# Paged attention on one core: value rows of tokens half a page apart, keys ordered by half page

## The chip, the cores and the metric

The kernel runs on one core of a Trainium2 chip. Its engines are TensorE (PE; its weight loads are shown apart as PEld), VectorE (DVE), ScalarE (ACT), GpSimd (POOL) and SyncE (SP, which issues most DMAs). The metric is the device time of one execution in microseconds, as the median of several runs.

## The reference

`x` is (32, 32, 512): 32 batches of 32 tokens. A first block (an S4-like long convolution, then causal grouped attention) is added to `x`; the second block, which the change concerns, is a paged attention followed by a linear layer with LoRA:

```python
q = rope(rmsnorm(x @ Wq.T))            # 32 heads of 128 per token
k = rope(rmsnorm(x @ Wk.T)); v = x @ Wv.T   # 8 key/value heads of 128
kc = k_cache[block_table].reshape(B, 512, 8, 128)   # 16 pages of 32 tokens
vc = v_cache[block_table].reshape(B, 512, 8, 128)
k_all = concat([kc, k], axis=1); v_all = concat([vc, v], axis=1)   # 544 keys
valid = concat([arange(512) < cache_len, ones(32)])
probs = softmax(where(valid, q @ k_all.T / sqrt(128), -1e30))
o = probs @ v_all                      # 4 query heads share a key head
x = x + ffn(o @ Wo.T)
```

The softmax sum does not depend on the order of the 544 keys, so long as scores, mask and values use the same one.

## The kernel before

The program is a chain of blocks: convolution, first attention, the second block's projections (`cached_qkv`, with transposes at L1185), `cached_attention`, and `output_ffn`. Only `cached_attention` and what it reads are touched.

It goes through 32 batches, two per turn of its loop (`slot` 0 and 1), and in each through 8 key/value heads; `i` counts the 16 heads of a turn. A head serves 4 query heads of 32 tokens, so it has 128 query rows. What each engine does per head, in the order that is written out by hand in its `body`:

- ACT and DVE split the head's keys (128 x 544) into a high and a low fp32r part, `k_hi` (L1412) and `k_lo` (L1501); in the profile these tiles show as `wo_hi` and `wo_lo`, whose memory they share. The keys lie in SBUF as page, head, token. Head 0 of a batch is not split.
- PE computes the scores (`scores`): for heads 1 to 7 in three fp32r passes (L457 to L459), in two parts of 288 and 256 columns (`ENDS`, `MIDDLES`), each of which lies in one PSUM bank; for head 0 directly from the keys in plain f32 (L1562). A plain f32 product shows as two MATMULs and two LDWEIGHTS in the profile.
- DVE masks the scores and finds their minimum (L1512), ACT takes the exponent and its sum (L1417), DVE normalises (L1521).
- Three heads later, PE transposes the 512 cached columns of the probabilities in four pieces of 128 (`transposes`, L1581); the probabilities are the stationary operand. ACT copies the result out of PSUM (L1425).
- Four heads later, PE multiplies the values with the turned probabilities (`values`, L1602). Every fourth head, ACT gathers the new tokens' probabilities of four heads (L1435), PE turns them (L1587), and at the end of a batch adds their values (L1609). ACT then copies the batch's outputs out (L1234).

The value cache is gathered by POOL with two indirect DMAs a batch (L1364); a gathered row holds `RUN` = 2 tokens, neighbours in their page, so that partition p has tokens 2p and 2p + 1 (of 256) side by side. The transposes therefore take every second column, once the even and once the odd ones. SP loads 16 key pages, the new keys and the queries of a batch (L887, L903, L904) as soon as the splits of the batch that used that half of the buffers are done. Semaphores are waited on by count; PE issues strictly in the written order: scores of head i, transposes of head i - 3, values of head i - 4.

Of the kernel before, what the change touches and what calls it, by code (L numbers as in the profile page):

```python
# [15 lines left out]
F32 = mybir.dt.float32  # L16
F32R = mybir.dt.float32r
I32 = mybir.dt.int32
ALU = mybir.AluOpType
# [3 lines left out]
P = 128  # L23
B, S, E = 32, 32, 512
# [9 lines left out]
RUN = 2  # L34
GATHERS = CACHE // (P * RUN)
KEYS = CACHE + S
SCALE = float(D) ** -0.5
THETA = 10000.0
EPS = 1e-6
# [41 lines left out]
def constants():  # L81
    c = np.zeros((P, C_COLS), np.float32)
    p = np.arange(P)
    c[:, C_ID:C_ID + P] = np.eye(P)
    steps = np.concatenate([np.arange(I_STEPS) * J_STEPS, np.arange(I_STEPS) * J_STEPS, np.arange(J_STEPS), [1, 1]])
    c[:, C_LSTEP:C_LSTEP + ANG] = steps
    c[:, C_SHIFT:C_SHIFT + I_STEPS] = 0.25
    c[:64, C_SHIFT + 2 * I_STEPS:C_SHIFT + ANG - 2] = 0.25
    c[:, C_SHIFT + ANG - 2] = 0.25
    c[:64, C_RE] = 1  # L90
    c[64:, C_IM] = 1
    c[:, C_LPOS:C_LPOS + EC] = p[:, None] + P * np.arange(EC)
    c[:, C_INVF:C_INVF + D // 2] = np.float32(1.0) / np.float32(THETA) ** (np.arange(0, D, 2, dtype=np.float32) / np.float32(D))
    c[:, C_SPOS] = p % S
    c[:, C_CAUSAL:C_CAUSAL + S] = np.where(np.arange(S)[None, :] <= (p % S)[:, None], 0.0, -BIG)
    c[:, C_KEYPOS:C_KEYPOS + CACHE] = np.arange(CACHE)
    c[:, C_KEYPOS + CACHE:C_PART] = -BIG
    c[:, C_PART] = p
    per_page = PSIZE // RUN
    c[:, C_RUNPAGE:C_RUNPAGE + NPP] = np.arange(NPP)[None, :] % (P // per_page) == (p // per_page)[:, None]  # L100
    c[:, C_RUNPOS] = p % per_page
    return c
# [1140 lines left out]
def cached_attention(nc, io, cst, x_res, wo, tables):  # L1243
# [5 lines left out]
    with ExitStack() as ctx:  # L1249
# [64 lines left out]
        MIDDLES = (slice(LONG, KEYS), slice(0, SHORT))  # L1314
        FROM = (E - LONG, E + KEYS - LONG)
        score_at = lambda n, part: p_score[:, FROM[n] + part.start:FROM[n] + part.stop]
        half_heads = lambda a, slot, n: a[:, slot, n * HQ * S // 2:(n + 1) * HQ * S // 2]

        QUERY_AT = {1: slice(P, HQ * S // 2), HK // 2: slice(HQ * S // 2, HQ * S)}
# [79 lines left out]
        @block.scalar  # L1399
        def _(act):  # L1400
            def split_hi(m, i):
                r = m * RB + i
                slot, k = i // HK, i % HK
                if k == 0:
                    return
                if k == 1:
                    act.wait_ge(kq_in[slot], LOADS * m + LOADS)
                if not (isinstance(r, int) and r < 2):
                    act.wait_ge(scores_done, r - 1)
                if k in QUERY_AT:  # L1410
                    nc.scalar.activation(q_hi[:, slot, QUERY_AT[k]], queries[:, slot, QUERY_AT[k]], ACT.Copy).then_inc(q_hi_ready, 1)
                nc.scalar.activation(k_hi[:, i % 2, :].rearrange("p (n s) -> p n s", s=S), keys[slot][:, :, k, :], ACT.Copy).then_inc(k_hi_ready, 1)  # L1412

            def exponent(m, i):
                r = m * RB + i
                act.wait_ge(masked, r + 1)
                nc.scalar.activation(probs[:, i % 8, :], probs[:, i % 8, :], ACT.Exp, bias=low[:, i % 4:i % 4 + 1],  # L1417
                                     scale=-1.0, accum_out=total[:, i % 4:i % 4 + 1]).then_inc(exp_done, 1)

            def take_turned(m, i):  # L1420
                r = m * RB + i
                act.wait_ge(turned, r + 1)
                if not (isinstance(r, int) and r < 2):
                    act.wait_ge(val_done, r - 1)
                nc.scalar.activation(probs_t[:, i % 2, :, :], p_turn[:, :, :], ACT.Copy).then_inc(turned_taken, 1)  # L1425

            def gather_new(m, i):

                if i % NEW == NEW - 1:
                    q = i // NEW  # L1430
                    n = m * QUADS + q
                    act.wait_ge(probs_ready, m * RB + i + 1)
                    if not (isinstance(n, int) and n < 2):
                        act.wait_ge(new_turned, n - 1)
                    nc.scalar.activation(probs_n[:, q % 2, :, :], probs[:, q % 2 * NEW:(q % 2 + 1) * NEW, CACHE:KEYS],  # L1435
                                         ACT.Copy).then_inc(new_gathered, 1)

            def take_turned_new(m, q):
                n = m * QUADS + q
                act.wait_ge(new_turned, n + 1)  # L1440
                if not (isinstance(n, int) and n < 2):
                    act.wait_ge(new_done, 2 * m + q // 2)
                nc.scalar.activation(probs_nt[:, q % 2, :], p_val[:, 0, (2 + q % 2) * P:(3 + q % 2) * P], ACT.Copy).then_inc(new_taken, 1)

            def take_values(m, slot):
                if not (isinstance(m, int) and m == 0):
                    act.wait_ge(out_stored[slot], 32 * m)
                wo.take_values(nc, act, outs, slot, 2 * m + slot)

            def late(m, i):  # L1450
                take_turned(m, i)
                if i % NEW == NEW - 1:
                    take_turned_new(m, i // NEW)

            def later(m, i):
                if i % HK == HK - 1:
                    take_values(m, i // HK)

            def body(m, first):
                for i in range(RB):  # L1460
                    split_hi(m, i)
                    step_of(m, i - 4, first, gather_new)
                    step_of(m, i - 5, first, late)
                    step_of(m, i - 2, first, exponent)
                    step_of(m, i - 6, first, later)

            body(0, True)
            _loop(act, 1, B // 2, lambda m: body(m, False))
            for i in range(RB, RB + 6):
                if i - 4 < RB:  # L1470
                    gather_new(LAST, i - 4)
                if i - 5 < RB:
                    late(LAST, i - 5)
                if i - 2 < RB:
                    exponent(LAST, i - 2)
                if i - 6 < RB - 1:
                    later(LAST, i - 6)
                if RB < i <= RB + G:
                    act.wait_ge(wo_in, 16)
                    nc.scalar.activation(wo.hi[:, 0, i - RB - 1, :], wo.raw[:, 0, i - RB - 1, :], ACT.Copy).then_inc(wo_hi_ready, 1)  # L1480

        @block.vector
        def _(v):
# [8 lines left out]
            def split_lo(m, i):  # L1492
                slot, k = i // HK, i % HK
                if k == 0:
                    return
                if k in QUERY_AT:
                    v.wait_ge(q_hi_ready, 4 * m + 2 * slot + (1 if k == 1 else 2))
                    v.tensor_tensor(q_lo[:, slot, QUERY_AT[k]], queries[:, slot, QUERY_AT[k]],
                                    q_hi[:, slot, QUERY_AT[k]].bitcast(F32), ALU.subtract).then_inc(q_lo_ready, 1)
                v.wait_ge(k_hi_ready, splits_to(m, i))  # L1500
                v.tensor_tensor(k_lo[:, i % 2, :].rearrange("p (n s) -> p n s", s=S), keys[slot][:, :, k, :],  # L1501
                                k_hi[:, i % 2, :].rearrange("p (n s) -> p n s", s=S).bitcast(F32), ALU.subtract).then_inc(k_lo_ready, 1)

            def mask_scores(m, i):
                r = m * RB + i
# [42 lines left out]
        def _(pe):  # L1548
            def scores(m, i):
# [5 lines left out]
                else:  # L1555
                    if k in QUERY_AT:
                        pe.wait_ge(q_lo_ready, 4 * m + 2 * slot + (1 if k == 1 else 2))
                    pe.wait_ge(k_lo_ready, splits_to(m, i))

                def product(part):  # L1560
                    if k == 0:
                        return pe.matmul(score_at(i % 2, part), queries[:, slot, 0:P],  # L1562
                                         keys[slot][:, part.start // S:part.stop // S, 0, :], start=True, stop=True)
                    return three_pass(pe, score_at(i % 2, part), q_hi[:, slot, k * P:(k + 1) * P], q_lo[:, slot, k * P:(k + 1) * P],
                                      k_hi[:, i % 2, part], k_lo[:, i % 2, part], True, True)

# [8 lines left out]
            def transposes(m, i):  # L1575
# [2 lines left out]
                if not (isinstance(r, int) and r < 1):  # L1578
                    pe.wait_ge(turned_taken, r)
                for n in range(4):  # L1580
                    mm = pe.transpose(p_turn[:, n, :], probs[:, i % 8, n // RUN * P * RUN + n % RUN:(n // RUN + 1) * P * RUN:RUN], ident)  # L1581
                mm.then_inc(turned, 1)
                if i % NEW == NEW - 1:

# [285 lines left out]
def layouts(inputs):  # L1870

    def lay(a):
        return np.ascontiguousarray(a)
# [18 lines left out]
        "q_norm": lay(inputs["L0_cond2_q_norm_w"]),  # L1892
        "k_norm": lay(inputs["L0_cond2_k_norm_w"]),
        "k_pages": lay(np.asarray(inputs["L0_cond2_k_cache"]).transpose(0, 3, 2, 1).reshape(PAGES, D, HK * PSIZE)),
        "v_pages": lay(np.asarray(inputs["L0_cond2_v_cache"]).reshape(PAGES, PSIZE, HK * D)),
        "w_o_t": lay(np.asarray(inputs["L0_cond2_Wo"]).T),
        "lora_a": lay(np.asarray(inputs["L0_ffn_lora_A"]).reshape(LORA_N * RANK, E)),
        "lora_b_t": lay(np.asarray(inputs["L0_ffn_lora_B"]).transpose(0, 2, 1).reshape(LORA_N * RANK, E)),
# [43 lines left out]
```

## Time and profile before

| | |
|---|---|
| time, median of 3 runs | 1679.98 us |
| lowest and highest run | 1676.84 and 1681.23 us |
| span of the profiled execution | 1678.2 us |
| PE, DVE, ACT busy | 1620.1, 1112.6, 943.8 us |
| mean granted TensorE clock | 0.995 of full speed |

The span goes from the first to the last instruction of the profiled execution; the profile gives no other time of that execution, and the runs were timed apart from it. Busy times are sums over the whole program, whose blocks have different limits; the attention lies roughly between 860 and 1450 us. Matmuls are pipelined, so the durations shown for successive ones overlap: how fast PE goes is read from the times at which they start.

### The profile page before, as it was taken

What the parts mean: (1) busy time and instruction counts of PE and PEld (TensorE: products, weight loads), DVE (VectorE), ACT (ScalarE), POOL (GpSimd) and SP (SyncE); (2) the same over time, 40 slices, a digit from 0 to 9 for tenths busy, and PEclk for the clock granted to TensorE, in tenths of its full rate; (3) what the DMA queues carried; (4) which work ended last, traced back from release to release, by engine and by line L of the source; (5) the groups of instructions that cost most, each with busy time, mean ns of one, the idle gap of its engine ahead of it and who ended that gap; (6) DMA issues with size and microseconds to landing.
All of it is one profiled execution on the core that took longest, in us unless ns stands there. A gap on an engine that the chain in (4) does not pass through costs nothing. (4 is left out here: it accounts for less than half of the span.)

```text
span 1678.2 us, 34103 instructions
## 1 busy us (share of the span) xinstructions
PE 1620.1 (97%) x10792; PEld 1416.9 (84%) x10792; DVE 1112.6 (66%) x2941; ACT 943.8 (56%) x2392; POOL 284.7 (17%) x306
## 2 busy tenths in 40 slices
PE   2899999999999999999979999999999999999998
PEld 2787888888888788888869999999999999977777
DVE  8404543454446657777768888888888888864443
ACT  3224223232322257667668999999999999822221
POOL 1000000000000146556521111111111111022210
PEclk9999999999999999999989999999999999999999
DMA  6621222201210333433568999999999999595401
GB/s 232 209 90 48 70 70 69 69 19 50 69 63 26 144 118 109 132 118 122 160 233 266 302 301 291 315 301 293 300 308 307 284 309 305 182 319 143 122 13 50
DMA packets 230095, 290.69 MB, mean 173 GB/s; under 512 B 17658, under 2 KB 181914, under 8 KB 221850
## 3 DMA queue, kind: packets, MB, share of 16 engines
q1 hardware_dynamic: 220826, 222.90, 42.3%
q0 software_dynamic: 9216, 67.11, 11.7%
q8 instruction: 30, 0.49, 0.1%
q14 instruction: 23, 0.19, 0.0%
HBM read 237.44 MB, written 50.41 MB: 172 GB/s over the span
## 5 line engine op out<-in xcount | busy, mean ns | idle before, releaser
L1602 PE MATMUL p_val<-probs_t,vals 128*128 128x128 f32 x2048 | 271.0, 275 | 1.6 <-DMA vals<-in_v_pages,rows_now 1.6
L1602 PEld LDWEIGHTS p_val<-probs_t,vals 128*128 128x128 f32 x2048 | 251.5, 193 | 1.8 <-DMA vals<-in_v_pages,rows_now 1.8
L1512 DVE CUSTOM_DVE_ANT_0 probs<-p_score,mask 128x544 f32<-128x544 f32 x256 | 184.4, 720 | 58.8 <-issue 53.6
L1417 ACT ACTIVATE probs<-probs,low 128x544 f32<-128x544 f32 x256 | 190.1, 743 | 0.3 <-DVE low L1512 0.3
L1581 PE MATMUL p_turn<-cst,probs 128*128 128x128 f32 x1024 | 166.3, 285 | 0.1
L1412 ACT ACTIVATE wo_hi<-keys 128x544 fp32r<-128x544 f32 x224 | 145.6, 650 | 31.6 <-PE p_score L459 30.1
L1501 DVE TENSOR_TENSOR wo_lo<-keys,wo_hi 128x544 fp32r<-128x544 f32 x224 | 161.8, 722 | 0.7 <-ACT wo_hi L1412 0.7
L457 PE MATMUL p_tile<-w_hi,y_hi 128*128 128x512 f32 x384 | 156.7, 408 | 2.4 <-PEq L470 2.4
L1425 ACT ACTIVATE probs_t<-p_turn 128x512 f32<-128x512 f32 x256 | 149.0, 582 | 9.3 <-PE p_turn L1581 9.2
L457 PE MATMUL p_score<-wo_hi,q_hi 128*128 128x288 f32 x448 | 149.4, 333 | 1.9 <-DVE low L1512 1.0
L1071 POOL TENSOR_TENSOR w_lo<-w_raw,w_hi 128x512 fp32r<-128x512 f32 x44 | 57.8, 1318 | 549.1 <-DVE w_hi L1109 532.7
L459 PE MATMUL p_tile<-w_hi,y_lo 128*128 128x512 f32 x384 | 150.4, 392 | 0.0
L458 PE MATMUL p_tile<-w_lo,y_hi 128*128 128x512 f32 x384 | 149.7, 390 | 0.0
L1581 PEld LDWEIGHTS p_turn<-cst,probs 128*128 128x128 f32 x1024 | 145.1, 206 | 2.2 <-issue 0.7
L1521 DVE TENSOR_SCALAR probs<-probs,inverse 128x544 f32<-128x544 f32 x256 | 128.9, 503 | 9.1
L459 PE MATMUL p_score<-wo_hi,q_lo 128*128 128x288 f32 x448 | 129.6, 289 | 0.0
L458 PE MATMUL p_score<-wo_lo,q_hi 128*128 128x288 f32 x448 | 129.2, 288 | 0.0
L1050 ACT ACTIVATE squared<-p_tile 128x128 f32<-128x128 f32 x320 | 84.0, 277 | 76.1 <-PE p_tile L459 76.0
L457 PE MATMUL p_proj<-y_hi,w_hi 128*128 128x512 f32 x320 | 126.4, 395 | 0.2 <-DVE w_lo L696 0.2
L458 PE MATMUL p_proj<-y_lo,w_hi 128*128 128x512 f32 x320 | 124.7, 390 | 0.0
L459 PE MATMUL p_proj<-y_hi,w_lo 128*128 128x512 f32 x320 | 124.5, 389 | 0.0
L1081 POOL TENSOR_TENSOR part_a<-part_a,part_b 128x512 f32<-128x512 f32 x80 | 103.2, 1290 | 99.0 <-DVE part_b L1151 96.9
(218 smaller groups left out, 3541.6 us busy)
## 6 DMA issues: line engine op xcount, KB each, us to landing
keys<-in_k_pages SPq DMA_DIRECT2D x512, 128.0 KB
qk_new<-x_res SPq DMA_DIRECT2D x80, 256.0 KB, 2.2
x_res<-qk_new SPq DMA_DIRECT2D x32, 512.0 KB
o_new<-x_res SPq DMA_DIRECT2D x32, 512.0 KB, 7.9
w_raw<-in_w_vkq_t SPq DMA_DIRECT2D x12, 1024.0 KB, 5.7
w_raw<-in_w_qkv_t SPq DMA_DIRECT2D x10, 1024.0 KB, 8.5
toep<-kpad SPq DMA_DIRECT2D x32, 256.0 KB, 4.2
w_raw<-in_w_dense_t SPq DMA_DIRECT2D x8, 1024.0 KB, 5.4
```

Source lines behind the costliest of these rows:

```text
L457: pe.matmul(out, a_hi, b_hi, start=start, stop=False)
L458: pe.matmul(out, a_hi, b_lo, start=False, stop=False)
L459: return pe.matmul(out, a_lo, b_hi, start=False, stop=stop)
L1081: nc.gpsimd.tensor_tensor(part_a[:, i % 4, :, :], part_a[:, i % 4, :, :], part_b[:, i % 4, :, :], ALU.add).then_inc(rotated, 1)
L1412: nc.scalar.activation(k_hi[:, i % 2, :].rearrange("p (n s) -> p n s", s=S), keys[slot][:, :, k, :], ACT.Copy).then_inc(k_hi_ready, 1)
L1417: nc.scalar.activation(probs[:, i % 8, :], probs[:, i % 8, :], ACT.Exp, bias=low[:, i % 4:i % 4 + 1], scale=-1.0, accum_out=total[:, i % 4 ...
L1425: nc.scalar.activation(probs_t[:, i % 2, :, :], p_turn[:, :, :], ACT.Copy).then_inc(turned_taken, 1)
L1501: v.tensor_tensor(k_lo[:, i % 2, :].rearrange("p (n s) -> p n s", s=S), keys[slot][:, :, k, :], k_hi[:, i % 2, :].rearrange("p (n s) -> p ...
L1512: v.tensor_tensor_reduce(out=probs[:, i % 8, :], in0=score_at(i % 2, slice(0, KEYS)), in1=mask[:, i // HK, :], scale=1.0, scalar=3e38, op0 ...
L1521: v.tensor_scalar(probs[:, i % 8, :], probs[:, i % 8, :], inverse[:, i % 4:i % 4 + 1], None, ALU.mult).then_inc(probs_ready, 1)
L1581: mm = pe.transpose(p_turn[:, n, :], probs[:, i % 8, n // RUN * P * RUN + n % RUN:(n // RUN + 1) * P * RUN:RUN], ident)
L1602: mm = pe.matmul(p_val[:, h, half * P:(half + 1) * P], vals[:, slot, c // RUN, c % RUN * HK * D + k * D:c % RUN * HK * D + (k + 1) * D], p ...
```

## The change

The value pages are laid out so that a gathered row holds two tokens that are half a page (16 tokens) apart. The keys' order follows: when split, they are written as the first halves of all 17 pages (16 cached and the new tokens; 272 columns, `RUN_KEYS`) and then the second halves. The table of key positions for the mask is put into the same order. A transpose then takes 128 neighbouring columns. The gather of the new tokens' probabilities takes two runs of 16 per head where it took one of 32. Head 0, which reads the keys raw, needs one access pattern for each half: its first part of 288 columns becomes a product of 272 columns (17 first halves) and one of 16 (the second half of page 0), and its second part one of 256 (16 second halves).

```diff
+RUN_KEYS = KEYS // RUN
...
-    c[:, C_KEYPOS:C_KEYPOS + CACHE] = np.arange(CACHE)
-    c[:, C_KEYPOS + CACHE:C_PART] = -BIG
+    key_pos = np.full((RUN, NPP + 1, PSIZE // RUN), -BIG, np.float32)
+    key_pos[:, :NPP] = np.arange(CACHE).reshape(NPP, RUN, PSIZE // RUN).transpose(1, 0, 2)
+    c[:, C_KEYPOS:C_PART] = key_pos.reshape(1, KEYS)
...
+        in_runs = lambda a: a.rearrange("p (r n c) -> p r n c", r=RUN, c=PSIZE // RUN)
+        of_head = lambda a, k: a[:, :, k, :].rearrange("p n (r c) -> p r n c", r=RUN)
...
-                nc.scalar.activation(k_hi[:, i % 2, :].rearrange("p (n s) -> p n s", s=S), keys[slot][:, :, k, :], ACT.Copy).then_inc(k_hi_ready, 1)
+                nc.scalar.activation(in_runs(k_hi[:, i % 2, :]), of_head(keys[slot], k), ACT.Copy).then_inc(k_hi_ready, 1)
...
-                    nc.scalar.activation(probs_n[:, q % 2, :, :], probs[:, q % 2 * NEW:(q % 2 + 1) * NEW, CACHE:KEYS],
+                    new = probs[:, q % 2 * NEW:(q % 2 + 1) * NEW, :].rearrange("p h (r n) -> p h r n", r=RUN)[:, :, :, CACHE // RUN:RUN_KEYS]
+                    nc.scalar.activation(probs_n[:, q % 2, :, :].rearrange("p h (r c) -> p h r c", r=RUN), new,
                                          ACT.Copy).then_inc(new_gathered, 1)
...
-                v.tensor_tensor(k_lo[:, i % 2, :].rearrange("p (n s) -> p n s", s=S), keys[slot][:, :, k, :],
-                                k_hi[:, i % 2, :].rearrange("p (n s) -> p n s", s=S).bitcast(F32), ALU.subtract).then_inc(k_lo_ready, 1)
+                v.tensor_tensor(in_runs(k_lo[:, i % 2, :]), of_head(keys[slot], k),
+                                in_runs(k_hi[:, i % 2, :]).bitcast(F32), ALU.subtract).then_inc(k_lo_ready, 1)
...
+                def raw_product(part, pages, run):
+                    at = slice(run * PSIZE // RUN, (run + 1) * PSIZE // RUN)
+                    return pe.matmul(score_at(0, part), queries[:, slot, 0:P], keys[slot][:, pages, 0, at], start=True, stop=True)
+
                 def product(part):
+                    if k == 0 and part is end:
+                        raw_product(slice(0, RUN_KEYS), slice(0, NPP + 1), 0)
+                        return raw_product(slice(RUN_KEYS, LONG), slice(0, 1), 1)
                     if k == 0:
-                        return pe.matmul(score_at(i % 2, part), queries[:, slot, 0:P],
-                                         keys[slot][:, part.start // S:part.stop // S, 0, :], start=True, stop=True)
+                        return raw_product(part, slice(1, NPP + 1), 1)
...
-                    mm = pe.transpose(p_turn[:, n, :], probs[:, i % 8, n // RUN * P * RUN + n % RUN:(n // RUN + 1) * P * RUN:RUN], ident)
+                    at = n % RUN * RUN_KEYS + n // RUN * P
+                    mm = pe.transpose(p_turn[:, n, :], probs[:, i % 8, at:at + P], ident)
...
-        "v_pages": lay(np.asarray(inputs["L0_cond2_v_cache"]).reshape(PAGES, PSIZE, HK * D)),
+        "v_pages": lay(np.asarray(inputs["L0_cond2_v_cache"]).reshape(PAGES, RUN, PSIZE // RUN, HK * D).transpose(0, 2, 1, 3).reshape(PAGES, PSIZE, HK * D)),
```

## Rows read from the trace of the kernel before

**Rows 1.** The page: busy time by engine; the span in 40 slices, tenths.
```profile
PE 1620.1 (97%) x10792; PEld 1416.9 (84%) x10792; DVE 1112.6 (66%) x2941; ACT 943.8 (56%) x2392; POOL 284.7 (17%) x306
...
PE   2899999999999999999979999999999999999998
...
ACT  3224223232322257667668999999999999822221
...
DMA  6621222201210333433568999999999999595401
```

**Rows 2.** Table by stretch, attention: us, busy us (instructions) by engine, clock, DMA, GB/s.
```profile
900.00:1440.00 540.00, 540.00 (x4728) 528.56 (x4727) 478.12 (x1461) 492.50 (x1110) 75.83 (x145) 1.00 0.94 302
```

**Rows 3.** Waits, 900 to 1430 us: who waited for whom, total us, times, longest.
```profile
POOL pool_carrier L1369 <- PE p_val L1602: 430.1, 28, 15.5
DVE probs L1512 <- issue: 45.0, 81, 0.8
ACT wo_hi L1412 <- PE p_score L459: 25.1, 57, 0.8
```

**Rows 4.** One line, L1234: duration ns min/median/max, first and last start us.
```profile
L1234 ACT ACTIVATE x_res<-p_val x30: 1028/1028/1028, 895.0 to 1431.8; 128x1024 f32<-128x1024 f32 x30
```

**Rows 5.** Groups by line and form, whole span: busy us, mean ns, idle before.
```profile
L1602 PE MATMUL p_val<-probs_t,vals 128*128 128x128 f32 x2048 | 271.0, 275 | 1.6 <-DMA vals<-in_v_pages,rows_now 1.6
L1602 PEld LDWEIGHTS p_val<-probs_t,vals 128*128 128x128 f32 x2048 | 251.5, 193 | 1.8 <-DMA vals<-in_v_pages,rows_now 1.8
L1581 PE MATMUL p_turn<-cst,probs 128*128 128x128 f32 x1024 | 166.3, 285 | 0.1
...
L1581 PEld LDWEIGHTS p_turn<-cst,probs 128*128 128x128 f32 x1024 | 145.1, 206 | 2.2 <-issue 0.7
...
L1185 PE MATMUL p_turn<-cst,part_a 128*128 128x128 f32 x320 | 48.2, 274 | 3.8 <-POOL part_a L1081 3.8
...
L1185 PEld LDWEIGHTS p_turn<-cst,part_a 128*128 128x128 f32 x320 | 39.8, 140 | 14.0 <-POOL part_a L1081 4.3
```

**Rows 6.** Timeline of PE, 1013 to 1019 us: start us, us from first start to last end.
```profile
1014.80 1.08 PE L1562 MATMUL p_score<-keys,x_res 128*128 128x288 f32 x4
1015.72 0.63 PE L1581 MATMUL p_turn<-cst,probs 128*128 128x128 f32 x4
1016.18 1.06 PE L1602 MATMUL p_val<-probs_t,vals 128*128 128x128 f32 x8
...
1017.71 0.29 PE L459 MATMUL p_score<-wo_hi,q_lo 128*128 128x256 f32 x1
1017.83 0.64 PE L1581 MATMUL p_turn<-cst,probs 128*128 128x128 f32 x4
1018.31 0.94 PE L1602 MATMUL p_val<-probs_t,vals 128*128 128x128 f32 x7
```

**Rows 7.** Groups by line and form: weight loads of 128 and of 32 columns.
```profile
L1562 PEld LDWEIGHTS p_score<-keys,x_res 128*128 128x128 f32 x128 | 22.7, 197 | 9.2 <-DMA keys<-in_k_pages 3.6 <-issue 2.0
...
L790 PEld LDWEIGHTS p_score<-q_t,k_t 128*32 128x32 f32 x512 | 13.0, 109 | 6.4 <-issue 5.3 <-ACT k_t L619 1.1
```

**Rows 8.** Groups, PE, 1470 to 1640 us: moving operand of 16 runs of 32.
```profile
L457 PE MATMUL p_out<-o_hi,wo_hi 128*128 128x512 f32 x224 | 89.9, 401 | 0.0
```

**Rows 9.** Groups, PE, 1655 to 1675 us: the same, moving operand of one run.
```profile
L457 PE MATMUL p_out<-o_hi,wo_hi 128*128 128x512 f32 x29 | 11.3, 389 | 0.0
```

**Rows 10.** Groups by line and form: splits on ACT and DVE.
```profile
L1501 DVE TENSOR_TENSOR wo_lo<-keys,wo_hi 128x544 fp32r<-128x544 f32 x224 | 161.8, 722 | 0.7 <-ACT wo_hi L1412 0.7
...
L1412 ACT ACTIVATE wo_hi<-keys 128x544 fp32r<-128x544 f32 x224 | 145.6, 650 | 31.6 <-PE p_score L459 30.1 <-PE p_score L1562 1.1
...
L745 DVE TENSOR_TENSOR y_lo<-x_res,y_hi 128x512 fp32r<-128x512 f32 x8 | 5.5, 686 | 0.1
L400 DVE TENSOR_TENSOR y_lo<-keys,y_hi 128x512 fp32r<-128x512 f32 x8 | 5.4, 674 | 0.9 <-ACT y_hi L320 0.9
L646 ACT ACTIVATE y_hi<-x_res 128x512 fp32r<-128x512 f32 x8 | 5.1, 633 | 15.7 <-DVE x_res L683 15.7
L320 ACT ACTIVATE y_hi<-keys 128x512 fp32r<-128x512 f32 x8 | 5.0, 625 | 13.7 <-DVE keys L394 13.7
```

## The prediction

> **What bounds the kernel now.** I read the page first. TensorE (PE) is busy 97% of the span and is full in nearly every slice; the paged attention is the stretch in which ScalarE (ACT) and the DMA are near their limits too [rows 1]. The change touches only that stage, so the question is whether PE still sets its pace there. The table by stretch, for 900 to 1440 us, says yes: PE is busy 540.0 of 540.0 us at granted clock 1.00 (the 2.4 GHz level), against 492.5 for ACT (91%) and 478.1 for VectorE (DVE, 89%); the DMA is at 0.94 [rows 2]. A busy PE could still be a PE with stretched instructions, so I read the waits next. No engine waits long for the DMA in this stage, PE does not appear among the waiters, and ACT waits 25.1 us for PE's score matmuls, 57 times [rows 3]. PE is late, the others wait for it. The chain of waits on the page ends in the last stage alone and says nothing on the attention.
>
> The pace: the copy of a batch's outputs (L1234) runs 30 times between 895.0 and 1431.8 us, 536.8 / 29 = 18.51 us a batch, or 2.31 us a head [rows 4]. So what counts is time from the start of one PE instruction to the start of the next, which I call a step. A nanosecond of step saved or added per head is worth 256 ns.
>
> **The transposes.** Each head has four (L1581), whose stationary operand is the head's probabilities with a column step of 2; afterwards the step is 1. Another line, L1185, does four transposes of the same shape and type from plain columns, so this trace holds the comparison. From the start of the first to the end of the fourth, L1581 takes 166.3 / 256 = 650 ns and L1185 48.2 / 80 = 602 ns [rows 5]. Taking off one mean duration (285 and 274) and dividing by the three steps inside, a step is 122 ns at step 2 and 109 ns at step 1. The weight load tells why: 206 ns with step 2, 140 ns plain, 66 ns longer [rows 5]. In the timeline a usual group starts at 1017.83 and the value matmuls follow at 1018.31: 480 ns for four steps, 120 each. Behind the long first-head matmuls, where the loads had time to run ahead, the group takes 1015.72 to 1016.18 = 460 ns, although the columns are just as strided [rows 6]. So the pace of the usual group is set by its weight loads, and a shorter load should show.
>
> I take 12 ns (121 less 109) for all four steps, the last one included, under which the plain load of the values waits: 48 ns in each of 7 x 32 = 224 usual heads, and 460 - 4 x 109 = 24 to 28 ns in the 32 first heads. 224 x 48 = 10.75 us and 32 x 28 = 0.90 us: **11.6 us less**. Upper bound: 48 ns and a further 2 ns at the step before the group, everywhere, 12.8 us. Lower bound, if the mechanism holds: the pace of the value matmuls, also from plain columns, is (1060 - 275) / 7 = 112 ns [rows 5, 6]; then 4 x (120 - 112) = 32 ns in 224 heads and 12 ns in 32, 7.6 us.
>
> The Trainium skill speaks against this. Its page "Advanced Engine Details and Errata", section "Memory Cachelines", gives SBUF lines of 16 bytes and says that two hits on a line are enough to hide the memory's latency. A step of two 4-byte columns leaves two hits a line, so by that rule these transposes lose nothing to the stride and would gain nothing. The trace of before disagrees (206 against 140 ns), and I go by it; the rule's outcome is the first rival.
>
> **The first head of a batch, scored raw.** It is computed with plain f32 matmuls straight from the keys, and each f32 product is two PE instructions, each with its own weight load. Now there are two products, of 288 and 256 columns: four instructions, from 1014.80 to 1015.72 = 920 ns [rows 6]. Scaled by 544 x 2 columns that is 0.85 ns a column, so the columns bound them and the loads hide. Afterwards there are three: 272, 16 and 256 columns. The columns are the same in number; the new product brings two instructions of 16 columns, and under them two loads of 128 columns that have nothing to hide behind: the second one's own, and that of the 256-column product. What such a load costs as a step: one of 32 columns takes 109 ns and one of 128 columns 193 (values) to 197 ns (these matmuls) [rows 5, 7]: 84 ns for 96 columns, 0.87 ns a column, 112 ns for 128; the value matmuls, which run at 112 ns, agree. So the three products take 920 - 32 x 0.85 + 2 x 112 = 1117 ns, **197 ns more** a batch, times 32 = **6.3 us more**. Bounds: nothing, if the short instructions cost their columns alone; and 2 x 197 - 27 = 367 ns, 11.7 us in all, if each whole load is exposed.
>
> **Reads in runs of 16.** The keys were read in runs of 32 columns and are now read in runs of 16. For PE at one column per clock, short runs cost something: in the output stage the matmul from 16 runs of 32 takes 401 ns, the same one from a single run 389 [rows 8, 9], 0.75 ns a run. The raw products have 17, 1 and 16 runs where they had 9 and 8, so 2 x 17 x 0.75 = 26 ns a batch, 0.8 us; but their pace is 0.85 ns a column, two clocks, which gives the read time to hide, so I take nothing and keep the 0.8 us for the range. For ACT and DVE the nearest rows have still shorter runs: L320 reads 512 elements in runs of 4 in 625 ns, L646 the same from one run in 633; on DVE L400 takes 674 and L745 686 [rows 10]. So the key splits (L1412, L1501) and the gather of the new keys (L1435), which change from 32 to 16, cost nothing. If that cover failed: ACT has 9% of 18.51 us, 1.6 us a batch, free, so each of the seven splits may grow by 0.23 us before PE has to wait, DVE's by 0.28.
>
> **What moves nothing.** The mask's positions and the order of tokens in the value pages are other contents of the same tables; the gathers keep their count, rows and bytes, and no DMA, wait or queue order is added. Behind the longer raw head, the waits for its scores come 0.2 us later once a batch, with ACT and DVE idle for about a tenth of the time.
>
> **Sum.** -11.6 + 6.3 = -5.3 us. The profiled span is 1678.2 us, the runs shown have a median of 1679.98, so 1.8 us lie around the span; the change is inside it. 1680.0 - 5.3 = **1674.7 us**, 0.32% less. About 0.3%, 5.0 us, is what a measurement of this kernel can tell from no change, so the forecast sits at that line. With its bounds (7.6 to 12.8 off, about 5 to 7 on) its own range is 1672 to 1679.
>
> **Rivals.**
> 1. *The stride is not what the transposes pay for.* Step stays 120 ns; only the added product remains: 1680.0 + 6.3 = **1686.3**, slower. It decides the sign once a head saves less than 6.3 / 256 = 25 ns, half of what I count on. For it: plain loads of the values take 193 ns [rows 5], so not every plain load is a short one, and L1185 may owe its 140 ns to something else. The skill's rule above is on this side too. Against it: the 460 ns group, and that L1185 is the same operation. 8 in 100.
> 2. *The small product is nearly free*, its weights (the same queries) being loaded ahead: 1680.0 - 11.6 + 0 = **1668.4**; half free gives 1671.5. For it: loads overlap matmuls everywhere in this trace. Against it: the value matmuls at 112 ns, not the 109 of the transposes, look bound by loads. 12 in 100.
> 3. *The small product costs a whole exposed load twice*: 1680.0 - 11.6 + 11.7 = **1680.1**, no change. For it: nothing but the lack of a row with so few columns behind a full load. 8 in 100.
> 4. *Another engine takes PE's place.* DMA at 0.94, ACT at 0.91: if transfers lengthen at a faster pace, they keep 18.51 us and the gain is lost: **1680**, or up to 1683 with the raw head's delay. Against it: 18.51 - 0.17 us still leaves ACT at 92%. 7 in 100.
>
> The forecast has the other 65 in 100. It falls on either side of 1675, somewhat more often below. **Faster** by over 0.3%: 0.37 of the forecast's 0.65 and rival 2's 0.12, together 0.49. **Slower**: rival 1 and a little of 4, 0.10. **Within 0.3%**: 0.41. The range 1668.5 to 1682 leaves out rival 1, half of rival 2 and the ends of the runs' own spread.
>
> **What the profile after would show.** Right: the weight load of the transposes near 140 ns and their group of four near 602 ns instead of 650; six raw instructions in place of four and about 1.12 us from the first to the transposes behind; 18.51 us a batch down to about 18.34; PE still busy without a gap; splits on ACT and DVE at 650 and 722 ns. Wrong: loads still at 206 ns (rival 1); a raw head near 0.9 or 1.3 us (rivals 2, 3); PE waiting for keys, values, masks or splits in this stage (rival 4); a 16-run read that lengthens the raw 256- and 272-column matmuls by tens of ns or more.

## The result, and the profile after

The changed kernel takes 1675.02 us (median of 11 runs, 1674.12 to 1676.63) against 1678.74 us for the kernel before (11 runs, 1676.84 to 1681.23). The ratio is 0.9978, with a 95% interval of 0.9970 to 0.9986: 3.7 us less, between 2.4 and 5.0. That is a gain, and less than the 0.3% at which the prediction drew its line. The profiled execution has a span of 1674.4 us.

The groups by line and form of the kernel after, whole span (busy us, mean ns, idle before), to set beside [rows 5, 7, 10]:

```profile
L1506 DVE TENSOR_TENSOR wo_lo<-keys,wo_hi 128x544 fp32r<-128x544 f32 x224 | 161.9, 723 | 0.7 <-ACT wo_hi L1416 0.7
L1593 PE MATMUL p_turn<-cst,probs 128*128 128x128 f32 x1024 | 154.9, 274 | 0.5 <-ACT probs_t L1429 0.5
L1416 ACT ACTIVATE wo_hi<-keys 128x544 fp32r<-128x544 f32 x224 | 145.9, 651 | 24.0 <-PE p_score L461 17.6 <-PE p_score L1567 6.4
L1593 PEld LDWEIGHTS p_turn<-cst,probs 128*128 128x128 f32 x1024 | 120.0, 141 | 4.2 <-issue 0.7 <-DVE probs L1526 0.4
L1567 PEld LDWEIGHTS p_score<-keys,x_res 128*128 128x128 f32 x192 | 29.7, 196 | 8.2 <-DMA keys<-in_k_pages 3.7 <-issue 1.8
...
L1440 ACT ACTIVATE probs_n<-probs 128x128 f32<-128x128 f32 x64 | 18.7, 293 | 0.0
```

The weight load of the transposes (L1593, formerly L1581) is down from 206 to 141 ns, and a group of four, from the first start to the last end, from 650 to 154.9 / 256 = 605 ns. The splits of the keys, which now read runs of 16, take 651 and 723 ns where they took 650 and 722.

The timeline of PE after, at the same place in a batch as [rows 6] (start us, us to the last end):

```profile
1014.85 1.28 PE L1567 MATMUL p_score<-keys,x_res 128*128 128x272 f32 x6
1015.97 0.60 PE L1593 MATMUL p_turn<-cst,probs 128*128 128x128 f32 x4
1016.41 1.06 PE L1614 MATMUL p_val<-probs_t,vals 128*128 128x128 f32 x8
...
1018.06 0.60 PE L1593 MATMUL p_turn<-cst,probs 128*128 128x128 f32 x4
1018.49 1.06 PE L1614 MATMUL p_val<-probs_t,vals 128*128 128x128 f32 x8
```

From the first transpose to the values it is 0.43 to 0.44 us, where it was 0.48 in a usual head and 0.46 behind the raw head. The raw head has six instructions and takes 1015.97 - 1014.85 = 1.12 us instead of 0.92. The pace of the stage, from the copies of the outputs (L1236, formerly L1234), and the table of 900 to 1440 us, beside [rows 4] and [rows 2]:

```profile
L1236 ACT ACTIVATE x_res<-p_val x30: 1027/1029/1029, 896.1 to 1428.4; 128x1024 f32<-128x1024 f32 x30
```
```profile
900.00:1440.00 540.00, 540.00 (x4822) 527.63 (x4822) 485.35 (x1472) 496.87 (x1119) 94.48 (x145) 1.00 0.94 305
```

(1428.4 - 896.1) / 29 = 18.355 us a batch, 0.155 less than 18.51. PE is still busy without a gap, ACT and DVE are slightly fuller, and the DMA share is as before.

Adding up the steps of PE (start to next start) over the 25 batches from the fifth on shows where the time went. The columns stand for the kernels before and after and for three of the experiments below:

```
us a batch                  before   after    e1       e3       e6
raw first head               0.919   1.116   0.919    0.919    0.919
transposes (8 groups)        3.861   3.485   3.491    3.486    3.486
values of cached tokens      6.755   6.780   6.776    6.775    6.754
scores of heads 1 to 7       5.869   5.869   5.878    5.879    5.897
new tokens (L1587, L1609)    1.103   1.103   1.103    1.103    1.104
batch                       18.507  18.353  18.167   18.163   18.160
```

The transposes give 0.376 us, the raw head takes 0.197 back, and the values take another 0.025, which was in no term of the prediction.

### The profile page after: what moved, and what is told of

Its sections match the earlier page's. It is cut to its first block and busy times, and to the rows that moved or that the text cites. A ratio compares the mean times of both kernels' runs of the same rounds, so it can differ in the third digit from the quotient of the medians.

```text
span 1674.4 us, 34231 instructions
## 1 busy us (share of the span) xinstructions
PE 1616.6 (97%) x10856; PEld 1412.0 (84%) x10856; DVE 1115.7 (67%) x2941; ACT 944.4 (56%) x2392; POOL 304.5 (18%) x306
## 3 DMA queue, kind: packets, MB, share of 16 engines
q0 software_dynamic: 9216, 67.11, 11.5%
## 5 line engine op out<-in xcount | busy, mean ns | idle before, releaser
L1593 PE MATMUL p_turn<-cst,probs 128*128 128x128 f32 x1024 | 154.9, 274 | 0.5 <-ACT probs_t L1429 0.5
L1593 PEld LDWEIGHTS p_turn<-cst,probs 128*128 128x128 f32 x1024 | 120.0, 141 | 4.2 <-issue 0.7
```

Of the source, the lines that this page charges most:

```text
L1593: mm = pe.transpose(p_turn[:, n, :], probs[:, i % 8, at:at + P], ident)
```

## The experiments

**e1: the transposes alone.** The kernel before; values meet the probabilities of other tokens.

```diff
-mm = pe.transpose(p_turn[:, n, :], probs[:, i % 8, n // RUN * P * RUN + n % RUN:(n // RUN + 1) * P * RUN:RUN], ident)
+mm = pe.transpose(p_turn[:, n, :], probs[:, i % 8, n * P:(n + 1) * P], ident)
```

> The kernel before, with its four transposes per head reading neighbouring columns (0 to 127, 128 to 255, ...) and nothing else changed; so the values are multiplied with the probabilities of other tokens than their own, and the output differs. Theory (the strided weight load sets the step of the transposes, PE sets the pace): weight load near 140 ns, group of four near 605 ns instead of 650, 18.51 us a batch down to about 18.14, and 10.5 to 11.6 us off the time of before: ratio 0.993 to 0.994. Rival (another engine or a wait takes over once PE gets faster, which is why the whole change gained 3.7 us and not 5.3): a batch stays above 18.25 us, under 8 us off, ratio over 0.995.

Measured: 1669.56 us against 1679.72, ratio 0.9936 (0.9923 to 0.9950), so 10.7 us less, between 8.4 and 12.9. Groups by line and form of e1, and its output copies:

```profile
L1581 PE MATMUL p_turn<-cst,probs 128*128 128x128 f32 x1024 | 154.8, 274 | 0.7 <-ACT probs_t L1425 0.7
L1581 PEld LDWEIGHTS p_turn<-cst,probs 128*128 128x128 f32 x1024 | 120.4, 141 | 4.4 <-issue 0.9 <-DVE probs L1521 0.4
```
```profile
L1234 ACT ACTIVATE x_res<-p_val x30: 1027/1027/1027, 895.7 to 1422.5; 128x1024 f32<-128x1024 f32 x30
```

18.17 us a batch. Nothing but the column step was touched, and the load fell from 206 to 141 ns: the stride is the cause. The rival, that another engine holds the pace above 18.25 us, falls.

**e2: the rest alone.** The changed kernel with the transposes put back to the line removed in e1; tokens are mixed up.

> The changed kernel, with only the transposes put back to every second column (so that they mix up tokens, and the output differs). What is left of the change is the raw head in three products and the reads in runs of 16. Theory (two exposed weight loads, 196 ns a batch): 18.70 us a batch, 6.3 us slower than before, ratio 1.0035 to 1.004. Rival (the short product is hidden or nearly free in the flow of the pipeline, and the gain of the transposes fell short): under 2.5 us slower, ratio under 1.0015.

Measured: 1685.46 us, ratio 1.0033 (1.0021 to 1.0045), 5.5 us more. Its copies (L1236) give (1418.5 - 895.2) / 28 = 18.69 us a batch:

```profile
L1236 ACT ACTIVATE x_res<-p_val x29: 1028/1029/1029, 895.2 to 1418.5; 128x1024 f32<-128x1024 f32 x29
```

So the raw head in three products is paid in full, with or without the faster transposes. The two halves of the change add up: -10.7 and +5.5, each with an interval of some 2 us to either side, make -5.2, against -3.7 for both, whose interval reaches to -5.0; in steady batches -0.34 and +0.18 make -0.16, against -0.155.

**e3: two boxes.** The changed kernel with its raw scores 16 columns further on in PSUM, so that each half of the keys is one product. The whole computation is kept.

```diff
+        RAW_FROM = E - RUN_KEYS
+        raw_at = lambda part: p_score[:, RAW_FROM + part.start:RAW_FROM + part.stop]
...
-in0=score_at(i % 2, slice(0, KEYS)), in1=mask[:, i // HK, :],
+in0=raw_at(slice(0, KEYS)) if i % HK == 0 else score_at(i % 2, slice(0, KEYS)), in1=mask[:, i // HK, :],
...
+return pe.matmul(raw_at(slice(run * RUN_KEYS, (run + 1) * RUN_KEYS)), queries[:, slot, 0:P], keys[slot][:, :, 0, at], start=True, stop=True)
...
-                    if k == 0 and part is end:
-                        raw_product(slice(0, RUN_KEYS), slice(0, NPP + 1), 0)
-                        return raw_product(slice(RUN_KEYS, LONG), slice(0, 1), 1)
                     if k == 0:
-                        return raw_product(part, slice(1, NPP + 1), 1)
+                        return raw_product(0 if part is end else 1)
```

> The changed kernel, with the raw head in two products of 272 columns, one for each half of all pages: its scores start 16 columns later in PSUM, so that the border between the halves falls on the border between two banks. The whole computation is kept. Theory (the product of 16 columns costs 197 ns a batch, runs of 16 cost nothing): raw head back to about 0.92 us, 18.16 us a batch, about 10 to 11 us faster than before, ratio 0.9935 to 0.994. Rival (the third product is not what the raw head pays, short runs are): raw head stays over 1.05 us, and the time stays near that of the changed kernel, ratio 0.997 to 0.998.

Measured: 1669.90 us, ratio 0.9938 (0.9925 to 0.9952), 10.4 us less than before. Timeline of PE in e3:

```profile
1016.46 1.08 PE L1569 MATMUL p_score<-keys,x_res 128*128 128x272 f32 x4
1017.38 0.60 PE L1593 MATMUL p_turn<-cst,probs 128*128 128x128 f32 x4
```

Two products take 0.92 us again, though each reads 17 runs of 16: the runs cost nothing, the small product cost the 197 ns. This version keeps what the transposes gain.

**e5: three products, none small.** e3 with the first 272 columns cut into 144 and 128 (9 and 8 pages), so that there are six instructions again, as in the changed kernel.

```diff
+                    if k == 0 and part is end:
+                        raw_product(0, 0, 9)
+                        return raw_product(0, 9, NPP + 1)
```

> The version with two boxes, with its first box of 272 columns cut into two products of 144 and 128: three products and six instructions again, as in the changed kernel, but none so short that a weight load could not hide behind it. Theory (the small product costs because two loads of 128 columns, 112 ns each, have only 16 columns to hide behind): raw head about 0.93 us, a batch about 18.17 us, within 0.5 us of the version with two boxes, ratio 0.9935 to 0.9945. Rival (every further product costs about 196 ns, whatever its width): raw head 1.12 us, 18.36 us a batch, ratio about 0.9975.

Measured: 1669.44 us, ratio 0.9942 (0.9926 to 0.9957). Timeline of PE in e5, first line for the raw head:

```profile
1013.24 1.09 PE L1570 MATMUL p_score<-keys,x_res 128*128 128x144 f32 x6
1014.17 0.60 PE L1596 MATMUL p_turn<-cst,probs 128*128 128x128 f32 x4
```

Six instructions in 0.93 us, against 1.12 in the changed kernel. So it is not the number of products that costs, but the small width of one. That the time goes into weight loads is read from the trace of the changed kernel, for the raw head that starts at 1014.85, from the loads that begin under the two instructions of 16 columns and the first of 256:

```profile
1015.32 0.19 PEld L1567 LDWEIGHTS p_score<-keys,x_res 128*128 128x128 f32 x1
1015.43 0.19 PEld L1567 LDWEIGHTS p_score<-keys,x_res 128*128 128x128 f32 x1
1015.54 0.19 PEld L1567 LDWEIGHTS p_score<-keys,x_res 128*128 128x128 f32 x1
```

They start 0.11 us apart, the pace of the value matmuls' loads, and the six instructions step by 232, 229, 29, 111, 299 and 216 ns: the two small ones and the first of 256 columns hold what is lost.

**e4: a step of four.** The kernel before with `probs[:, i % 8, n:n + 4 * P:4]` in the transposes; the output differs.

> The kernel before, with transposes that take every fourth column instead of every second (columns n, n+4, ...; the output differs). If the weight load pays for each 16-byte line that it opens (twice as many as at step 2): load well over 206 ns, and the step of a transpose some 190 to 250 ns, so 70 to 130 us slower. If it pays a fixed price for any stride: load 206 ns, step 120, time of before. If two hits on a line are enough and one is not: the same as the first, but then step 2 should have been free, which it was not.

One run took 1682.81 us. Groups by line and form of e4:

```profile
L1581 PE MATMUL p_turn<-cst,probs 128*128 128x128 f32 x1024 | 167.3, 286 | 0.1
L1581 PEld LDWEIGHTS p_turn<-cst,probs 128*128 128x128 f32 x1024 | 146.0, 208 | 2.1 <-issue 0.5
```

The load takes 208 ns, within 1% of the 206 at step 2, and a batch (1434.4 - 896.9) / 29 = 18.53 us, 0.02 more than before. A step of 4 costs what a step of 2 costs; of the three steps tried only 1 is cheaper. Of the 16-byte lines that the Trainium skill gives (page "Advanced Engine Details and Errata", section "Memory Cachelines"), a step of 4 opens twice as many as a step of 2. The price does not go by them.

**e6: the output copy in halves.** e3, with the copy of a batch's outputs from PSUM cut in two, so that the next batch's first head waits for the first half before its values and the third head for the second; `to` and `taken` are the outputs and the PSUM columns of the copy, arranged as before.

```diff
-nc.scalar.activation(outs..., self.p_val[:, :, 0:2 * P]..., ACT.Copy).then_inc(self.out_ready, 1)
+nc.scalar.activation(to[:, :, 0:2], taken[:, :, 0:2], ACT.Copy).then_inc(self.half_ready, 1)
+nc.scalar.activation(to[:, :, 2:4], taken[:, :, 2:4], ACT.Copy).then_inc(self.out_ready, 1)
...
-                if k == 0 and not (isinstance(n, int) and n < 1):
-                    pe.wait_ge(out_ready, 2 * m + slot)
+                if k in (0, 2) and not (isinstance(n, int) and n < 1):
+                    pe.wait_ge(wo.half_ready if k == 0 else out_ready, 2 * m + slot)
```

> The version with two boxes, and the copy of a batch's outputs out of PSUM in two halves: the values of a batch's first head wait for the first half only, those of the third head for the second. Theory (since the change, the first head's values wait some 25 ns a batch for that copy): the 25 ns go, 18.163 us a batch becomes about 18.138, 0.8 us in all; against before a ratio of 0.993 to 0.994, which the time alone can't tell from the version with two boxes. Rival (the 25 ns belong to the instruction and not to the wait): 18.16 us a batch; or the copy's second start on ScalarE, 0.2 us more a batch, delays PE: above 18.17.

Measured: 1668.29 us, ratio 0.9942 (0.9928 to 0.9956). The 25 ns (21 in e3) sit in one place. In the timeline of e3, ACT's copy, the PE groups around a batch's end, and the weight loads (PEld) of the first of them behind the copy:

```profile
1007.92 1.03 ACT L1236 ACTIVATE x_res<-p_val 128x1024 f32<-128x1024 f32 x1
```
```profile
1007.12 0.73 PE L1621 MATMUL p_val<-probs_nt,vals_new 32*128 32x128 f32 x16
...
1009.00 0.97 PEld L1614 LDWEIGHTS p_val<-probs_t,vals 128*128 128x128 f32 x8
1009.08 1.08 PE L1614 MATMUL p_val<-probs_t,vals 128*128 128x128 f32 x8
...
1011.18 1.06 PE L1614 MATMUL p_val<-probs_t,vals 128*128 128x128 f32 x8
```

The group behind the copy takes 1.08 us, every other one 1.06. Its loads start 0.05 us behind the copy's end (1007.92 + 1.03 = 1008.95). In e6 it takes 1.06 there too, and the loads start 0.46 us behind the end of the first half:

```profile
1002.60 0.60 ACT L1239 ACTIVATE x_res<-p_val 128x512 f32<-128x512 f32 x1
```
```profile
1001.81 0.73 PE L1624 MATMUL p_val<-probs_nt,vals_new 32*128 32x128 f32 x16
...
1003.66 0.97 PEld L1617 LDWEIGHTS p_val<-probs_t,vals 128*128 128x128 f32 x8
1003.77 1.06 PE L1617 MATMUL p_val<-probs_t,vals 128*128 128x128 f32 x8
```

So the wait belonged to the copy, as the theory said; but the batch shortens by 3 ns only, since the scores take 0.018 us longer (the table above). The prize did not come, and why the scores lengthened stays open.

**e7 and e8: second profiles of the kernels after and before**, unchanged.

> The changed kernel once more, for a second profile. Theory (the 0.8 us that the first two batches of the stage took longer than before come from where the stretch at half clock falls at the stage's start, which differs from execution to execution): 18.35 us a batch as in the first profile, but first two batches other than 24.87 and 20.49 us, by up to a microsecond either way. Rival (the change itself makes the start slower): 24.9 and 20.5 us again.

> The kernel before once more, for a second profile. Theory (chance at the stage's start): 18.51 us a batch as in the first profile, first two batches other than 24.29 and 20.27 us. Rival: 24.3 and 20.3 us again, and the 0.8 us belong to the change.

They took 1674.14 and 1678.36 us, one run each. First the start of the raw scores of the first batch, and the transposes before them, in the first profile after; then that start and the output copies, e7 and then e8:

```profile
857.14 0.66 PE L1187 MATMUL p_turn<-cst,part_a 128*128 128x128 f32 x4 [2.54 <-POOL part_a L1083]
859.38 2.52 PE L1567 MATMUL p_score<-keys,x_res 128*128 128x272 f32 x6 [1.59 <-PEq L927]
```

```profile
859.03 2.53 PE L1567 MATMUL p_score<-keys,x_res 128*128 128x272 f32 x6 [1.59 <-PEq L927]
```
```profile
L1236 ACT ACTIVATE x_res<-p_val x30: 1027/1029/1029, 894.0 to 1426.3; 128x1024 f32<-128x1024 f32 x30
```
```profile
858.06 2.15 PE L1562 MATMUL p_score<-keys,x_res 128*128 128x288 f32 x4 [1.59 <-PEq L925]
```
```profile
L1234 ACT ACTIVATE x_res<-p_val x30: 1028/1028/1028, 893.9 to 1430.1; 128x1024 f32<-128x1024 f32 x30
```

The changed kernel's pace repeats, 18.355 us a batch. The kernel before has 18.49 where it had 18.51: its transposes take 3.841 us a batch, 0.020 less, because one of the eight groups, at 0.50 us in the first profile, takes 0.48 like the others. So against e8 the transposes gain 0.356 us and the whole change 0.13.

The start of the changed kernel does not repeat: from the first raw scores to the first copy it is 35.0 us in e7 and 36.7 in the first profile (896.1 less 859.38). In the kernel before it is 35.8 in both profiles, and the first two batches take 24.21 and 20.39 us in e8 where they took 24.29 and 20.27; so e8's theory, that they would differ, missed. The rival, that the change slows the start, is not borne out, since e7's start is shorter than either of the kernel before; the start of the changed kernel is good for 1.7 us of chance.

## Why the prediction was right

The time fell into the range, with the sign of the sum, and the places were those named. The range, 1668.5 to 1682, would have held no change too; what bears the prediction out is that its two main terms were found each by itself. That 1675.02 came within 0.4 us of 1674.7 is luck: the base was 1.2 us too high (1679.98 of 3 runs, 1678.74 of 11), the gain 1.6 us too large (5.3 against 3.7), and the two nearly cancel.

- *Transposes, 11.6 us less.* By steps 0.376 x 32 = 12.0 us less against the first profile of before and 0.356 x 32 = 11.4 against e8; by time alone 10.7 (e1). The load is 141 ns, where L1185's was 140, and the step 109 as taken, in all four.
- *Raw head, 197 ns a batch, 6.3 us more.* By steps 0.197 us, 6.3 us; by time 5.5 (e2). That it is the small product, e3 and e5 show; that it is its exposed loads, which rested on a price per loaded column, the loads 0.11 us apart bear out. Rivals 2 and 3 (nearly free, or twice a whole load) fall.
- *Reads in runs of 16, nothing.* Shown by e3 for PE; 651 and 723 ns for ACT and DVE, and 293 for the gather (L1440) as before. The cover that the prediction held ready for DVE's splits is 0.30 us each (11.5% of 18.51, by seven) and not 0.28; nothing hung on it.
- *The rule of the Trainium skill, and rival 1.* By the Trainium skill's page "Advanced Engine Details and Errata", section "Memory Cachelines", the transposes would have stayed as they were. The runs disagree: 141 ns for a step of 1, 206 for 2, and 208 for 4, at which each line is hit once.
- *What moves nothing* was short of one wait. The prediction named ACT as the engine to watch (rival 4) and reckoned by its share of time, where what ended up late was one chain: the new tokens' values, then the copy of 1.03 us, then the first values of the next batch. Before, it had just fitted: those values' first load starts 0.05 us behind the copy's end before and after, but 2 ns behind the start of the last transpose before and 30 ns after. It takes 25 ns a batch, 0.8 us.

With that term the sum by steps is -12.0 + 6.3 + 0.8 = -4.9 us, or -4.3 against e8, where the prediction had -5.3. The spans of the first two profiles differ by 3.8 us: 30 batches at 0.154 us less make 4.6, and the first two batches together took 0.8 us more (45.36 against 44.55), a part that changes from run to run (43.60 in e7). The measured 3.7 us of the runs has an interval that reaches 5.0, so it does not tell these sums apart. The largest single chance had gone to a gain over 0.3%, 0.49 against 0.41 for what came: the forecast itself lay on that line. The 0.8 us of the missing wait alone do not decide it, since 3.7 + 0.8 = 4.5 us is still under 5.0.

## What to carry to other kernels

Where PE sets the pace, compare the step from start to start of the same instruction in two places of one trace: here a load that was longer by 66 ns was worth 12 ns a step, because the rest was hidden. Give a stationary operand neighbouring columns, but look at what the new order costs elsewhere: here a further product of 16 columns cost 0.197 us, most of its two weight loads, and half the gain went there; moving the border between two boxes to the border between two banks (e3) kept it, 10.4 us against 3.7. An engine with 8% of its time free, as ACT here, can still be late in one chain.

## What was not expected of the hardware

For these f32 transposes the weight load takes 141 ns from neighbouring columns and 206 to 208 ns from columns 2 or 4 apart: one price for both of the wider steps tried.

The lower clock level, 1.2 GHz, is granted in parts of the attention's start, around and after waits of PE of 2.54 and 1.59 us, and its place differs from run to run. The table of 856 to 900 us gives a granted clock of 0.81 in both profiles after (here the first, then e7) and 0.84 and 0.85 before; with the same 0.81 the first took 1.7 us longer to its first output copy than e7.

```profile
856.00:900.00 44.00, 35.16 (x229) 31.56 (x230) 28.72 (x87) 29.36 (x62) 9.51 (x12) 0.81 0.77 249
```
```profile
856.00:900.00 44.00, 37.13 (x248) 33.53 (x249) 30.48 (x93) 30.83 (x66) 8.70 (x12) 0.81 0.77 262
```

What differs is where the lower level falls beside PE's wait for the second batch's keys. The timeline of PE at that batch and the tables of 872 to 880 and 880 to 890 us, the first profile and then e7:

```profile
884.26 1.38 PE L1567 MATMUL p_score<-keys,x_res 128*128 128x272 f32 x6 [3.52 <-DMA keys<-in_k_pages]
```
```profile
872.00:880.00 8.00, 6.90 (x59) 6.90 (x60) 5.19 (x17) 4.67 (x12) 0.00 (x0) 1.00 1.04 384
880.00:890.00 10.00, 6.18 (x36) 5.54 (x35) 4.16 (x14) 4.42 (x10) 0.00 (x0) 0.83 0.97 289
```
```profile
883.63 1.38 PE L1567 MATMUL p_score<-keys,x_res 128*128 128x272 f32 x6 [1.83 <-DMA keys<-in_k_pages]
```
```profile
872.00:880.00 8.00, 7.44 (x50) 7.44 (x51) 4.29 (x15) 3.79 (x11) 0.00 (x0) 0.79 1.05 374
880.00:890.00 10.00, 7.88 (x63) 7.24 (x63) 6.46 (x21) 6.52 (x17) 0.00 (x0) 1.00 0.84 259
```

In the first profile PE waits 3.52 us for the keys and then runs the start of the second batch at the lower level; in e7 it has that stretch before the wait, which is shorter, 1.83 us. The first two batches take 24.87 and 20.49 us in the first and 24.60 and 19.00 in e7. The other profiles fall into the same two groups: waits of 3.3 to 3.7 us with a second batch of 20.3 to 20.6 us (before, e8, e1, e2, e4), or 1.7 to 2.0 with 18.9 to 19.0 us (e3, e5, e6). No run moved the stretch by itself, so that it is the cause is argued, not shown.
